# A perceiver block on eight cores: the cross-attention loop's scores and weighted values placed side by side, in even steps

**Profiler page.** One profiled execution on the slowest core, in us unless ns is written; L12 is line 12 of the kernel. 1 busy time (PEld: TensorE's weight loads), 2 busy tenths in 40 slices (PEclk: granted clock), 3 DMA queues, 4 the chain that ended last, 5 costly groups with the idle time before them and its releaser, 6 DMA issues.

```text
span 166.7 us, 3664 instructions; the slowest of 8 cores (165.7 to 166.7 us)
## 1 busy us (share of the span) xinstructions
PE 154.7 (93%) x1421; PEld 110.0 (66%) x1422; DVE 103.7 (62%) x302; ACT 77.3 (46%) x189; POOL 26.0 (16%) x41
## 2 busy tenths in 40 slices
PE   5968989879999999999999999999999899999893
PEld 1324734454786767868689777888747896588491
DVE  0867603865556979999728527464244793991881
ACT  3022534663744747658731846063221335536561
POOL 3060000600150404235100000000060004010100
PEclk9999999999999999999999999999999999999999
DMA  3899999977800021000598104103400350000001
GB/s 103 230 263 219 193 259 247 227 282 231 290 0 0 0 40 64 0 4 0 185 281 310 60 4 169 83 4 126 126 0 4 126 127 7 2 0 6 0 0 63
DMA packets 5174, 18.05 MB, mean 108 GB/s; under 512 B 1211, under 2 KB 1603, under 8 KB 4070
## 3 DMA queue, kind: packets, MB, share of 16 engines
q1 hardware_dynamic: 5158, 17.83, 37.8%
HBM read 16.45 MB, written 1.32 MB: 107 GB/s over the span
## 4 chain that ended last, share of the span: by engine, by line
PE 69%; issue 11%; ACT 7%; DMA 5%; DVE 5%; SPq 1%; POOL 0%; POOLq 0%; ACTq 0%
PE bank L1139 12%; PE bank L1156 11%; PE bank L1286 7%; PE bank L1203 5%; DMA a_wk<-in_Wk 5%; PE bank L1172 5%; PE bank L1210 5%; PE bank L1123 4%; PE bank L1185 4%; PE bank L1315 2%; PE bank L1098 2%; PE bank L1079 2%; ACT pr L495 2%; PE bank L1329 1%; PE bank L1382 1%
## 5 line engine op out<-in xcount | busy, mean ns | idle before, releaser
L472 ACT ACTIVATE kT<-bank 128x504 f32<-128x504 f32 x16 | 9.5, 591 | 20.4 <-PE bank L1139 20.1
L495 ACT ACTIVATE pr<-bank,negmax 128x252 f32<-128x252 f32 x32 | 14.6, 466 | 0.0
L479 ACT ACTIVATE v<-bank 128x512 f32<-128x512 f32 (+1 forms) x16 | 9.6, 600 | 8.7 <-PE bank L1156 8.7
L1203 PEld LDWEIGHTS bank<-pT,v 128*64 128x64 f32 x256 | 8.8, 137 | 5.3 <-issue 3.6
L792 DVE COPY oT<-bank 128x128 f32<-128x128 f32 x16 | 4.6, 286 | 12.1 <-PE bank L1203 12.1
L786 DVE TENSOR_SCALAR pr<-pr,rinv 128x252 f32<-128x252 f32 x32 | 11.1, 388 | 0.6
L1203 PE MATMUL bank<-pT,v 128*64 128x64 f32 x256 | 11.0, 228 | 0.0
L407 POOL TENSOR_TENSOR w_q<-w_raw,w_unit 128x1024 bf16<-128x1024 f32 x4 | 7.7, 1916 | 20.9 <-DVE w_raw L838 20.9
L771 DVE TENSOR_REDUCE negmax<-bank 128x2 f32<-128x504 f32 x16 | 10.7, 672 | 0.0
L501 ACT ACTIVATE pT<-bank 128x512 f32<-128x512 f32 x16 | 9.5, 596 | 1.1 <-PE bank L1185 1.1
L1185 PE MATMUL bank<-ident,pr 128*128 128x128 f32 x64 | 9.9, 277 | 0.0
(11 more groups left out here) (168 smaller groups left out, 354.5 us busy)
## 6 DMA issues: line engine op xcount, KB each, us to landing
w_ipa<-in_W_ipa SPq DMA_DIRECT2D x2, 768.0 KB, 17.9
ctx_raw<-in_ctxT SPq DMA_DIRECT2D x2, 512.0 KB, 14.9
a_wk<-in_Wk SPq DMA_DIRECT2D x2, 512.0 KB, 12.6
a_wq<-in_Wq SPq DMA_DIRECT2D x2, 512.0 KB, 14.2
a_wv<-in_Wv SPq DMA_DIRECT2D x2, 512.0 KB, 13.5
a_wo<-in_Wo SPq DMA_DIRECT2D x1, 1024.0 KB, 10.7
w_raw<-in_w_fc SPq DMA_DIRECT2D x1, 1024.0 KB, 7.4
w_raw<-in_w_proj SPq DMA_DIRECT2D x1, 1024.0 KB, 10.3
```

The lines of the kernel that those rows point to most:

```text
L479: act.activation(v[j // G % 2][0:m, j % G, :], v_bank[0:m, :], ACT.Copy).then_inc(S["v_done"], 1)
L495: m = act.activation(pr[q][:, b, 0:ORG], s_view[q][:, b, 0:ORG], ACT.Exp, bias=negmax[q][:, 0, b:b + 1], accum_out=sums[q][:, 0, b:b + 1])
L1203: m = pe.matmul(pv_bank[k * DH:(k + 1) * DH, b * T:(b + 1) * T], v[n % 2][:, 2 * b + j, col:col + DH], pT[i % 2][:, 2 * k + j, b * T:(b + ...
```

**Timings so far.**

- time, median of 3 runs: 171.63 us (170.15 to 174.99)
- profiled execution: its own time: 169.04 us
- profiled execution: span on the slowest core: 166.7 us (165.7 to 166.7 over the cores)
- TensorE busy, share of the span: 154.7 us, 93%
- VectorE busy: 103.7 us, 62%
- ScalarE busy: 77.3 us, 46%
- chain that ended last, by engine: TensorE 69%, issue 11%, ScalarE 7%, DMA 5%, VectorE 5%
- granted TensorE clock: 1.00 on seven cores, 0.998 on one

**Task.**

```python
# x: (32, 64, 256), context: (32, 256, 192), 16 heads of 64; end = 252
q_in = x @ Wq + _lora(x, q_down, q_up, q_alpha)
k_in = org_ctx @ Wk + _lora(org_ctx, k_down, k_up, k_alpha)   # 252 context tokens
v_in = org_ctx @ Wv + _lora(org_ctx, v_down, v_up, v_alpha)
out = _attention(q_in, k_in, v_in)                            # softmax over 252
out_ipa = _attention(q_in, ipa_ctx @ Wk_ipa, ipa_ctx @ Wv_ipa) # softmax over the other 4
out = out + out_ipa
x = x + (out @ Wo + bo + _lora(out, o_down, o_up, o_alpha))
...
x = x + causal self-attention with a relative bias (layernorm(x))
x = x + feed-forward with block-quantized operands (layernorm(x))
```

**Change tried.**

- TensorE: the scores move from the start of odd steps to even steps, behind the values, and right behind them stand both `pv` of the two steps before. At step 12 the scores stand behind the two `pv`. The last two `pv` follow the loop.
- The two `pv` of a pair write two halves of the bank and signal once; VectorE copies both in one instruction.
- VectorE makes both maxima of a pair, and ScalarE both exponentials, in odd steps, one of them before and one behind the copy of the transposed probabilities.
- Weight transposes and one set of queries, with their copies, move behind the transposes of their step. The copy of values and the image-token rows wait for the `pv` that read the buffer last.

```diff
 def value_copy(j):
+    wait(act, S["pv_full"], G // 2 * (j // G - 1))
     act.activation(v[j // G % 2][0:m, j % G, :], v_bank[0:m, :], ACT.Copy)...
@@ ScalarE loop
-                if 0 < i < STEPS - 1:
+                if i % 2 and i < STEPS - 1:
                     exps(i + 1)
...
+                pt_copy(i)
+                if i == 5:
+                    weight_copy(0)
+                if i % 2 and i < STEPS - 1:
+                    exps(i + 2)
...
+                if i == 8:
+                    weight_copy(2)
+                    weight_copy(3)
@@ VectorE
             def head_outputs(i):
+                first = 2 * i % PAIRS
                 dve.wait_ge(S["pv_full"], i + 1)
-                dve.tensor_copy(oT[:, i % PAIRS], pv_bank[:, 0:P]...)
+                dve.tensor_copy(oT[:, first:first + 2], pv_bank[:, 0:2 * P]...)
...
-                if 0 < i < STEPS - 1:
+                if i % 2 and i < STEPS - 1:
                     maxima(i + 1)
+                    maxima(i + 2)
...
-                if i:
-                    head_outputs(i - 1)
+                if i % 2 == 0 and i:
+                    head_outputs(i // 2 - 1)
@@ TensorE
             def pv(i):
...
-                m.then_inc(S["pv_full"], 1)
+                if i % 2:
+                    m.then_inc(S["pv_full"], 1)
@@ TensorE loop
-                if i % 2 and i + 1 < STEPS:
-                    scores((i + 1) // 2)
...
-                if i == 8:
-                    weight_transposes(2)
-                    weight_transposes(3)
-                if i:
-                    pv(i - 1)
...
                 if i + G < STEPS:
                     values(i + G)
+                if i % 2 == 0 and i + G < STEPS:
+                    scores(i // 2 + 1)
+                if i % 2 == 0 and i:
+                    pv(i - 2)
+                    pv(i - 1)
+                if i == STEPS - G:
+                    scores(i // 2 + 1)
...
                 transposes(i)
...
+                if i == 8:
+                    weight_transposes(2)
+                    weight_transposes(3)
...
             b_keys(0, 0)
+            pv(14)
+            pv(15)
             a_project(1, 1)
-            pv(15)
             a_project(1, 2)
```

More of the change, by code:

```diff
@@ L284, in image_values @@
                 sp.wait_ge(S["v_full"], G * n + 1)
+                wait(sp, S["pv_full"], G // 2 * (n - 1))
                 for b in range(TB):
@@ L598, in _ @@
                     key_copy(i + 3)
-                if i == 5:
-                    weight_copy(0)
-                if i == 8:
[L602 to L605, removed]
-                if 0 < i < STEPS - 1:
+                if i % 2 and i < STEPS - 1:
                     exps(i + 1)
@@ L615, in _ @@
                     image_keys_copy(1)
+                pt_copy(i)
[3 more added lines that the diff above has]
+                    exps(i + 2)
+                if i == 1:
+                    query_copy(1)
+                if i == 5:
+                    query_copy(2)
                 if i == 9:
                     query_copy(3)
-                pt_copy(i)
-                if i == 5:
-                    query_copy(2)
                 if i == 7:
                     weight_copy(1)
+                if i == 8:
+                    weight_copy(2)
+                    weight_copy(3)
                 if i == 14:
@@ L625, in _ @@
                     z_copy(0, 1)
-                    bk_copy(0, 0)
+            bk_copy(0, 0)
             bk_copy(0, 1)
@@ L790, in head_outputs @@
             def head_outputs(i):
+                first = 2 * i % PAIRS
                 dve.wait_ge(S["pv_full"], i + 1)
-                dve.tensor_copy(oT[:, i % PAIRS], pv_bank[:, 0:P].rearrange("p (b n) -> p b n", b=TB)).then_inc(S["o_done"], 1)
+                dve.tensor_copy(oT[:, first:first + 2], pv_bank[:, 0:2 * P].rearrange("p (k b n) -> p k b n", k=2, b=TB)).then_inc(S["o_done"], 1)
             def add_bias(stage, t):
@@ L1026, in _ @@
                     r_copy(0)
-            head_outputs(15)
+            head_outputs(STEPS // 2 - 1)
             a_residual(1)
@@ L1190, in pv @@
                 pe.wait_ge(S["pt_done"], i + 1)
+                at = i % 2 * P
                 if i == 0:
@@ L1196, in pv @@
                     pe.wait_ge(S[f"vipa_in{n % GROUPS}"], 16 * TB * (t + 1))
-                wait(pe, S["o_done"], i)
+                wait(pe, S["o_done"], i // 2)
                 for b in range(TB):
@@ L1202, in pv @@
                             col = (p // 2 * 2 + k) * P + p % 2 * DH
-                            m = pe.matmul(pv_bank[k * DH:(k + 1) * DH, b * T:(b + 1) * T], v[n % 2][:, 2 * b + j, col:col + DH],
+                            m = pe.matmul(pv_bank[k * DH:(k + 1) * DH, at + b * T:at + (b + 1) * T], v[n % 2][:, 2 * b + j, col:col + DH],
                                           pT[i % 2][:, 2 * k + j, b * T:(b + 1) * T], start=(j == 0), stop=(j == 1))
-                m.then_inc(S["pv_full"], 1)
+                if i % 2:
+                    m.then_inc(S["pv_full"], 1)
             def project(w, o, dst, pairs, full, fresh=True):
@@ L1214, in a_project @@
             def a_project(t, part):
-                pairs = (range(0, G), range(G, PAIRS - 1), range(PAIRS - 1, PAIRS))[part]
-                pe.wait_ge(S["o_done"], PAIRS * t + pairs[-1] + 1)
+                pairs = (range(0, G), range(G, PAIRS - 2), range(PAIRS - 2, PAIRS))[part]
+                pe.wait_ge(S["o_done"], (PAIRS * t + pairs[-1] + 1) // 2)
                 if part == 0:
@@ L1465, in _ @@
             for i in range(STEPS):
-                if i % 2 and i + 1 < STEPS:
-                    scores((i + 1) // 2)
                 if i == 1:
                     image_products(1)
-                if i == 5:
-                    weight_transposes(0)
                 if i == 9:
@@ L1479, in _ @@
                     keys(i + 3)
-                if i == 8:
-                    weight_transposes(2)
-                    weight_transposes(3)
-                if i:
-                    pv(i - 1)
-                if i == 2:
-                    queries(1)
                 if i == 9:
@@ L1497, in _ @@
                     image_keys(1)
+                    queries(1)
                 if i == 2:
@@ L1501, in _ @@
                 if i == 5:
+                    weight_transposes(0)
                     queries(2)
```

**Outcome.** The edit hardly moved the run time (+0.5%).

| | before | changed |
|---|---|---|
| median of 20 runs | 169.79 us | 170.89 us |
| profiled execution: its own time | 169.04 us | 170.87 us |
| span on the slowest core | 166.7 us | 168.4 us |
| granted TensorE clock, cores 4 to 7 | 0.998 to 1.00 | 0.983 |
| granted TensorE clock, cores 0 to 3 | 1.00 | 0.992 to 0.995 |

The ratio of the changed kernel to the one before is 1.005, with an interval of 1.0036 to 1.0064: slower, by about 0.9 us. In some executions of either kernel one die runs several per cent longer at a lower clock; ratios leave these out, and the first four experiments, in which they were the most, are told by the single times that are left. The 171.63 us that the prediction started from was the median of three runs, and 1.8 us above that of the twenty.

The account below looks back on a forecast made before the run. TensorE time was taken to bound the loop. Switches saved (3.3 us) plus slack of scores (0.3) less a stand at step 8 (0.8) were put at about 3 us, from 171.63 to 168.4 us, range 166.2 to 171.2.

Parts of the forecast that it names:

- 3.3 + 0.3 - 0.8: Whole kernel: switches saved, plus slack of scores, less TensorE's stand at step 8; put at about 3 us off the path.
- TensorE is the limit in the loop: Middle window of the loop: TensorE busy 15.00 of 15.00 us, ScalarE 8.44; VectorE's 14.20 us does not reach TensorE.
- Leaving a block of narrow matmuls costs about 0.20 us, and pairing saves 3.3 us in all: TensorE loop: two exits less per pair, 0.40 us; some 0.45 us over seven pairs, and one exit behind: 3.3 us.
- up to 0.1 us was forecast: Second `pv` of a pair starts without an entry from the full shape: up to 0.1 of its 0.62 us.
- The projection stands 0.8 us for the weight copies of step 8: Step 8: first output projection's bank waits for the first of two weight copies; TensorE stands about 0.8 us.
- Scores gain slack, worth 0.3 us: Loop: maxima and exponentials get a full step, which may give back some 0.3 us where TensorE waits.
- Later stages move up as they are: Behind the loop: later stages start earlier by what is saved, otherwise unchanged.
- the way to the other side: Steps 4, 8: value copies wait for own `pv`, delaying exponentials; TensorE loses 4 us or more, 173 us; over 2% slower 0.04.

Follow-up runs that it names:

- the first four experiments: Changed kernel on zeros 168.82 us; kernel before on zeros 169.29 to 170.07; changed, weight copies and projection moved, 167.15; kernel before with `pv` pairs alone 168.47, 167.91.

**Why the prediction was wrong.**

It forecast 168.4 us from 171.63 us, a gain of 3.2 us. Measured were 170.89 us against 169.79 us, a ratio of 1.005: a small loss. The bare time lies inside the forecast range (166.2 to 171.2 us), but only because the kernel before itself took 1.8 us less than the median of three runs that the forecast started from; that is luck. The forecast also took 0.4 us more than its own terms give: 3.3 + 0.3 - 0.8 is 2.8 us.

The main cause of the outcome: the change does free 3.0 us of TensorE work by fewer switches between matmuls that fill the array and narrow ones, but 2.3 us of it come back as TensorE waits, 1.4 us of them because the scores now need key copies that stand late in ScalarE's queue; and in the measured runs the clock of one die fell to 0.81 for some 15 us, which cost its cores about 1.9 us more. The loop adds up, core by core:

| loop on TensorE, us | work | waits | length |
|---|---|---|---|
| before, clock 1.00 | 84.70 | 0.96 | 85.66 |
| changed, clock 1.00 (the kernel run again) | 81.74 | 3.21 | 84.95 |
| changed, measured runs, core 7 at 0.983 | 83.65 | 3.23 | 86.88 |
| before with only the weighted values (`pv`) in pairs, clock 1.00 | 82.38 | 1.81 | 84.19 |
| changed, weight copies and projection moved, clock 1.00 | 81.6 | 1.5 | 83.1 |

Point by point:

- **TensorE is the limit in the loop.** Right before the change: 15.00 of 15.00 us busy in mid-loop, 0.96 us of waits in the whole loop. It was taken to stay so. But in the changed kernel 3.2 us of the loop are waits, 2.8 us of them for copies on ScalarE, which is busy for only 9.02 of the 15.00 us from 75 to 90 us.
- **Leaving a block of narrow matmuls costs about 0.20 us, and pairing saves 3.3 us in all.** The mechanism was right, and the total nearly: 84.70 - 81.74 is 3.0 us at full clock. With the two `pv` paired and nothing else moved, 2.3 us of that are there, with two `pv` at 1.08 us in place of 1.22 us, a gain of 0.14 us where up to 0.1 us was forecast. Putting the scores next to them brings 0.6 us, less than half of the 1.4 us that seven exits of 0.20 us would be. A likely reason, shown by no run alone: the 0.20 us was read from lengths between modelled ends. From start to start, five key matmuls took 1.33 us behind queries (67.71 to 69.04 us) and 1.35 us behind scores (72.47 to 73.82 us), so there was less to gain there. The Trainium skill, TensorEngine Tiling (Array Packing), section "Tiling Modes", says that a change of tiling mode drains TensorE; 1.35 us for five value matmuls behind a narrow block against 1.13 us behind the keys agrees.
- **The projection stands 0.8 us for the weight copies of step 8.** Exactly that: 0.80 us, and it went when the projection was put behind the keys.
- **Scores gain slack, worth 0.3 us.** This is the step that failed. The exponentials do have more time, but the scores moved ahead to the same step in which their last keys are made. Their wait is for the key copy: 0.2 us in step 4, 0.4 us in step 6 and 1.39 us in step 8, 2.0 us together, against 0.6 us before: a loss of 1.4 us in place of a gain of 0.3 us. Ahead of the key copy of step 8 ScalarE had two sets of exponentials, two other copies and a weight copy of 0.92 us to do, without a gap. It began them late, when the maxima were ready, and these stood behind 3.3 us of weight quantization on VectorE. The prediction did look at this queue, as the way to the other side, but at the value copies that wait for the `pv` of their own step. One did wait, 2.33 us in step 8, but it was done within about 0.1 us of the end of the transposes (82.47 us) that the next copy needs, so it cost TensorE next to nothing.
- **Later stages move up as they are.** They did (45.1 us behind the loop in both). Inside the loop TensorE has a new wait of 0.4 us for VectorE's copy of the second stage's queries, at 109 us, where a `pv` used to stand in between; a wait of 0.4 us for the copy of the last weighted values, at 119 us, went in return.
- **The clock was not in the sum.** In 19 of the 20 runs cores 4 to 7 had 0.980 to 0.983, and in the other one three of them. On core 7 the work was 83.65 us; with the same kernel run again at 1.00 it was 81.74 us: 1.9 us, and with it the sign of the result. Then the kernel took 168.89 us against 169.53 us, a ratio of 0.9957 (0.9939 to 0.9974), which is the 0.7 us by which its loop is shorter.

So without the clock the net gain is -3.0 + 2.3 = -0.7 us, and with it +1.2 us in the profiled loop. Waits as the larger loss are shown by taking them away: with two weight copies moved behind the key copies and the projection behind the keys, the waits fell by 1.8 us and the time to 166.95 us, a ratio of 0.9838 (0.9809 to 0.9867). These moves went together, so what each is worth is read from the waits alone. That the clock's fall makes the rest is shown by a core of the other die in the same execution (1.34 us less loop at equal waits and a mean clock of 0.995) and by the same kernel run again at full clock (1.93 us less loop at equal waits). What made the clock fall stays open. The kernel before was at full clock in the one profile of it that stands beside the twenty runs, and its medians agree (169.79 and 169.53 us), which speaks for a part of the changed kernel in it; but the changed kernel run again, and the one with less waits still, did not show it. Zeros in place of the context, tried where the clock did not fall with real data either, settle nothing.

**What to carry to other kernels.**

Count shape switches on TensorE and group narrow matmuls: five 512-column value matmuls took 0.2 us more behind a narrow block than behind the keys, and pairing two narrow blocks was worth 2.3 us of TensorE work in an 85 us loop. Before moving a consumer one step nearer to its producer, read the other engine's queue in its program order at the worst step, with the rare items in it (here a weight copy of 0.92 us), and not its mean load: ScalarE was about 60% busy there and still late. When a gain of 1% is missing, compare the granted clock core by core before explaining the schedule.

**What the runs showed of the hardware that was not expected.**

A die can be granted 0.81 of full clock for some 15 us in the middle of a kernel: five key matmuls of 1.15 us then take 1.31 us. Mean clocks of 0.980 to 0.983 show it in all twenty of the measured runs, while in 11 of the 12 executions when the same kernel ran again every core kept 0.997 or more; whether the chip makes the difference is not shown. In the profiled execution of the twenty the other die fell to the same level for about 4 us only, and in each of the twenty runs its cores kept a mean of 0.99 or more. The loop is otherwise very steady: when the changed kernel ran again, its length was 84.95 to 85.02 us on all eight cores, and zeros in place of the context did not change it.
